# Moving the key operations of an attention loop to other slots

### What does this kernel compute?

```python
lat, ctx = layer_norm(latents), layer_norm(context)
q = heads(lat @ Wq)
k, v = split(ctx @ Wkv)
k1, k2 = halves(heads(k))                       # 32 and 32 of each head's 64
k = concat([k1*cos - k2*sin, k2*cos + k1*sin])
attn = softmax(clip(q @ k.T * 64**-0.5, -11, 11))
out = (attn @ v) @ Wo + bo
```

### What does the change do?

For unit w = u+1, prepared during unit u, the sum of the first half is moved on VectorE from the end of the second slot to between that slot's two chunks, ahead of the second half's two products. ScalarE's cast of the first half is moved from the head of the third slot to the end of the second, and VectorE's low part from behind the third slot's first chunk to ahead of it. For the second half, the cast moves from the head of the last slot to its end, behind both exponentials, and the low part from between the last slot's chunks to behind both of them.

```diff
 # ScalarE
                     if jj == 0 and u > 0:
                         copy_o(u - 1)
-                    if jj == 2 and w < UNITS:
-                        high_k(w, 0)
-                    if jj == 3 and w < UNITS:
-                        high_k(w, 1)
                     if c < ST * UNITS:
                         exp_scores(c)
...
                     if jj == 0 and w < UNITS:
                         high_q(w)
+                    if jj == 1 and w < UNITS:
+                        high_k(w, 0)
+                    if jj == 3 and w < UNITS:
+                        high_k(w, 1)
 # VectorE
                     c = ST * u + 2 * jj + 2
+                    if jj == 2 and w < UNITS:
+                        low_k(w, 0)
                     if c < ST * UNITS:
                         clip_and_sum(c)
-                    if jj == 2 and w < UNITS:
-                        low_k(w, 0)
-                    if jj == 3 and w < UNITS:
-                        low_k(w, 1)
+                    if jj == 1 and w < UNITS:
+                        rope_sum(w, 0)
...
                         if jj == 1:
                             rope_terms(w, 1)
-                            rope_sum(w, 0)
                         if jj == 2:
                             rope_sum(w, 1)
+                        if jj == 3:
+                            low_k(w, 1)
```

### Where does the old version spend its time?

How to read it: one execution, slowest core, us unless ns; L and a number is a source line. 1 busy time by engine, 2 the same in 40 slices (tenths; PEclk the granted TensorE clock), 3 DMA queues, 4 the chain that set the end, 5 groups by cost and what they waited for, 6 DMA issues and landing times.

```text
span 532.3 us, 7171 instructions
## 1 busy us (share of the span) xinstructions
PE 467.5 (88%) x2540; PEld 289.0 (54%) x2540; DVE 426.1 (80%) x710; ACT 230.3 (43%) x320; POOL 35.7 (7%) x46
## 2 busy tenths in 40 slices
PE   0567789898989989898989899898989779999997
PEld 0556455454554545554545545455545356788875
DVE  5967988797988888887979888888879744768876
ACT  1457526446364545464463645454644421443000
POOL 4744600000000000000000000000000000000000
PEclk9769899999999999999999999999999799999999
DMA  8801021111211210131112112101101260000011
GB/s 188 240 18 41 1 64 55 23 40 39 83 39 42 79 41 25 36 95 27 41 38 83 39 42 80 41 25 36 40 22 41 55 223 17 25 0 2 1 39 40
DMA packets 36274, 28.00 MB, mean 53 GB/s; under 512 B 16744, under 2 KB 30064, under 8 KB 36240
## 3 DMA queue, kind: packets, MB, share of 16 engines
q1 hardware_dynamic: 36064, 27.43, 18.7%
q0 software_dynamic: 176, 0.14, 0.2%
HBM read 17.98 MB, written 1.11 MB: 36 GB/s over the span
## 4 chain that ended last, share of the span: by engine, by line
PE 55%; DVE 24%; ACT 6%; issue 6%; SPq 3%; POOL 3%; DMA 3%; ACTq 0%; DVEq 0%
PE psum L983 12%; PE psum L996 11%; PE psum L1123 8%; DVE psum_acc L700 8%; DVE probs L692 7%; ACT probs L470 6%; PE psum L944 5%; PE psum L967 4%; PE psum L927 4%; PE psum L1032 3%; PE psum L1005 3%; PE psum L1039 2%; DVE k_sin L655 2%; DVE k_rot L661 2%; DVE k_rot L656 2%
## 5 line engine op out<-in xcount | busy, mean ns | idle before, releaser
L470 ACT ACTIVATE probs<-psum 128x1024 f32<-128x1024 f32 x128 | 127.8, 1029 | 61.2 <-PE psum L983 61.2
L692 DVE TENSOR_SCALAR probs<-probs 128x1024 f32<-128x1024 f32 x128 | 89.6, 701 | 64.2 <-ACT probs L470 64.1
L996 PE MATMUL psum<-probs,v_sb 128*64 128x512 f32 x512 | 125.4, 611 | 0.0
L700 DVE TENSOR_TENSOR psum_acc<-psum_acc,probs 128x1024 f32<-128x1024 f32 x96 | 118.0, 1230 | 3.3
L983 PE MATMUL psum<-q_hi,k_hi 64*128 64x512 f32 x256 | 59.2, 458 | 31.2 <-DVE k_lo L665 27.1
L451 ACT CAST k_hi<-k_rot 128x512 fp32r<-128x512 f32 x32 | 19.8, 619 | 125.9 <-DVE k_rot L661 125.8
L983 PEld LDWEIGHTS psum<-q_hi,k_hi 64*128 64x128 f32 x256 | 24.5, 187 | 89.5 <-DVE k_lo L665 40.3
L996 PEld LDWEIGHTS psum<-probs,v_sb 128*64 128x64 f32 x512 | 31.3, 137 | 53.9 <-issue 45.2
L983 PE MATMUL psum<-q_hi,k_lo 64*128 64x512 f32 x256 | 51.6, 398 | 0.0
L983 PE MATMUL psum<-q_lo,k_hi 64*128 64x512 f32 x256 | 51.5, 398 | 0.0
L967 PE MATMUL psum<-wv_h,ctxT_h 128*128 128x256 f32 x128 | 39.4, 307 | 0.0
(11 more groups left out here) (139 smaller groups left out, 689.3 us busy)
## 6 DMA issues: line engine op xcount, KB each, us to landing
k_swap<-k_sin SPq DMA_DIRECT2D x128, 64.0 KB, 2.0
rden_b<-rden_scratch SPq DMA_DIRECT2D x32, 128.0 KB, 2.8
attn_T<-in_ctx_dram SPq DMA_DIRECT2D x4, 512.0 KB, 6.9
wqk_raw<-in_L_xattn_Wq_dram SPq DMA_DIRECT2D x8, 256.0 KB, 3.3
wqk_raw<-in_L_xattn_Wkv_dram SPq DMA_DIRECT2D x8, 256.0 KB, 3.5
wv_raw<-in_L_xattn_Wkv_dram SPq DMA_DIRECT2D x8, 256.0 KB, 3.7
W_nat<-in_L_ffn_W_dram SPq DMA_DIRECT2D x1, 2048.0 KB, 11.0
x_sb<-in_x_dram SPq DMA_DIRECT2D x2, 512.0 KB, 4.7
```

What stands on the lines that cost most here:

```text
L470: nc.scalar.activation(probs[:, c % P_SLOTS, :, :], scores[c % 2], ACT.Exp, scale=SCALE).then_inc(exp_done, 1)
L692: nc.vector.tensor_scalar(chunk(c), chunk(c), E_MIN, E_MAX, ALU.max, ALU.min).then_inc(clipped, 1)
L700: nc.vector.tensor_tensor(psum_acc[:, u % 2, :], prev, chunk(c), ALU.add).then_inc(summed, 1)
L996: last = nc.tensor.matmul(o_ps[head_rows(h), :], v_sb[:, u // 2 % 2, j, at + h * DHEAD:at + (h + 1) * DHEAD], probs[:, c % P_SLOTS, h, :], ...
```

### What were the times without the change?

| quantity | before |
|---|---|
| median time | 534.53 us (534.49 to 534.69) |
| the profiled execution's own time | 534.38 us |
| its span in the trace | 532.3 us |
| TensorE busy | 467.5 us (88%) |
| VectorE busy | 426.1 us (80%) |
| ScalarE busy | 230.3 us (43%) |
| idle of TensorE before the first score product (L983, q_hi with k_hi) | 31.2 us |
| of it released by the low part of the keys (L665) | 27.1 us |
| mean granted clock of TensorE | 0.978 |

### What was predicted before the run?

The prediction took TensorE to set the pace, busy 22.62 of 24.33 us with one wait per unit. Removing 1.4 us of wait in each of 15 units saves 21 us, giving 513.5 us, range 508 to 523.

### Faster or slower?

Faster: a run takes 4.7% less time than it did.

The kernel took 509.12 us (median of 4 runs, 507.49 to 512.05) beside 534.61 us for the kernel before; the ratio is 0.9527, 95% interval 0.9482 to 0.9571. The profiled execution took 507.49 us, its span is 505.4 us.

A forecast was written before the change was run, and what follows sets the result against it.

The forecast's parts named there:

- The main cause: Main loop: TensorE sets the pace and waits 1.70 us per unit for the first key half's late low part.
- merely later and harmless: Second key half: its operations become later, but are needed only in the next unit's second slot; no cost counted.
- the sum's new place: VectorE, second slot: first half's sum moves to where a clip stood and could begin near 216.5.
- 0.3 us of wait in each unit: TensorE's wait left per unit, because VectorE will lag in units that also split weights; gain 15 x 1.4 = 21 us.
- Its price of one wait: TensorE, ahead of the next unit's first scores: 1.70 us of waiting, from 221.25 to 222.95.
- the 25.5 of its sum: Attention loop: all 15 of TensorE's waits gone would give 15 x 1.70 = 25.5 us.
- The cost that the prediction foresaw: VectorE, ahead of the moved sum: 1.5 us waiting for swapped products, fitting into 3.7 us idle per unit.
- The rival by which VectorE becomes the pace at 24.6 us a unit: Loop: late swaps stall VectorE with clips queued behind the sum; about 538 us in all; chance of slower 0.04.

### Why was the prediction right, and where it was off?

- The main cause was named rightly: TensorE set the pace of the attention loop, and it stood idle in each unit until VectorE had made the low part of the first key half. That wait was 27.1 us in all before and 0.6 us after, and the unit fell from 24.39 to 22.47 us; 13 units of the trace hold 25.04 us of the span's 26.9 us. After the change TensorE is busy for the whole of these units, and in the unit read here the chain of waits is TensorE alone.
- The prediction credited the first half's three moves together, and called the second half's operations merely later and harmless. The whole gain comes only with both: the first half's moves alone gave 531.43 us (ratio 0.987), the second half's moves alone 535.09 us (0.9951), the whole 509.12 us (0.9527). The waits are in series. Once TensorE reaches the next unit's first scores earlier, it needs the exponential of those scores earlier as well, and in the old order that exponential stood on ScalarE behind the cast of the second half, which waits for VectorE's last sum. With the first half's moves alone TensorE waited 1.90 us in one unit for that exponential, 18.8 us in all where the kernel before had 3.1. The prediction had no term for this.
- Of the first half's three moves the prediction named the sum's new place first. The runs give the leading part to the low part's place: with the low part ahead of the third slot's clip and the second half moved, but the sum and the cast left where they were, the kernel took 511.00 us (0.9541), against 509.56 us (0.9522) for the whole change beside it. With all but the low part's move it took 523.36 us (0.9744). The low part's move alone gave 524.70 us (0.975), and with the earlier sum and cast added to it 531.43 us (0.987): without the second half's moves, those two cost time.
- Mis-sized terms: the prediction left 0.3 us of wait in each unit, 15 x 1.4 = 21 us, and forecast 513.5 us. Almost none was left, 0.6 us in all. Its price of one wait was right: in the 13 units the waits on the low part took 22.1 us, 1.70 us each. The 15 waits together took 27.1 us and not the 25.5 of its sum, since the last of them, behind these units, was one of 3.32 us. A unit gained 1.93 us: 1.71 of idle time, and 0.22 by which TensorE's own busy time shrank (294.89 us in the 13 units before, 292.06 after). The prediction had no term for the second; about half of it is what the second half's moves alone saved (24.39 to 24.27 us a unit), and the rest was not traced.
- The cost that the prediction foresaw came: VectorE waits for the swapped rows at the sum's new place, 15.0 us in 14 waits, 1.07 us each where 1.5 had been estimated. It fits, as forecast, into idle time that VectorE has; TensorE does not wait behind it in the loop (0.5 us, once, in a second profile). In the kernel with the first half's moves alone the same wait (20.1 us) hurt, since the second half's sum, which the exponentials then wait for, comes later by it.
- The rival by which VectorE becomes the pace at 24.6 us a unit did not come: VectorE is busy 21.01 of 23.00 us in the loop.
- On ScalarE the trace shows the order of the program at work: with the first half's moves alone it idled 5.25 us ahead of a cast, and for the last 4.5 us of these the scores for the exponential behind it lay ready. The Trainium skill, page "PSUM — Partial Sum Buffer", section "Engine vs sequencer instructions", says that the queues of ScalarE and VectorE are strictly first in, first out; by that rule an instruction that waits holds up all behind it, and the 5.25 us agree.

Not separated: which of the second half's two moves, the cast or the low part, carries its share; the argument is for the cast, since the exponential stands behind it, and that was only argued from the timeline.

### What carries over to other kernels?

Where the pace-setting engine waits for the last link of a preparation chain, look first at what stands ahead of that link on its own engine: moving one subtraction ahead of a clip and an addition was worth 0.93 us a unit here. Then follow the pace-setting engine to its next need and see whether that comes earlier too: of 24.39 us a unit, the second half's later place saved 0.12 us alone, the first low part's earlier one 0.94, and both together 1.75. An earlier place for an operation that only makes its engine wait is no gain by itself: the earlier sum and cast brought 0.12 us a unit with the other moves in place, and cost 0.47 us (23.45 to 23.92) without the second half's.

### What did the runs show of the hardware?

Behind the 13 units nothing was gained. The DMA of the output weights is issued behind the last unit's small transfers, which wait for VectorE; TensorE reaches its first use earlier and stands idle 7.39 us where it had stood 3.10 us. The 16 matmuls behind it took 6.41 us where they had taken 3.72. The kernel before had a long wait of its own a little earlier in that stretch, for the last unit's low part. Timeline of the kernel before, then of the changed one, TensorE:

```profile
418.19 0.80 PE L983 MATMUL psum<-q_hi,k_hi 64*128 64x512 f32 x2 [3.32 <-DVE k_lo L665]
...
429.06 3.72 PE L1032 MATMUL psum<-wo_sb,attn_T 128*128 128x256 f32 x16 [3.10 <-DMA wo_sb<-in_L_xattn_Wo_dram]
...
399.42 6.41 PE L1033 MATMUL psum<-wo_sb,attn_T 128*128 128x256 f32 x16 [7.39 <-DMA wo_sb<-in_L_xattn_Wo_dram]
```

Busy time and granted clock by stretch (the number behind POOL is the clock), the first row from the kernel before, the others from the changed one:

```profile
418.00:421.00 3.00, 2.81 (x12) 1.84 (x12) 2.69 (x5) 0.36 (x1) 0.00 (x0) 0.50 0.00 0
...
380.00:392.00 12.00, 12.00 (x68) 5.66 (x66) 11.38 (x16) 7.29 (x10) 0.00 (x0) 1.00 0.16 39
399.00:403.00 4.00, 3.58 (x9) 2.86 (x10) 0.00 (x0) 0.00 (x0) 0.00 (x0) 0.50 1.08 357
...
407.00:411.00 4.00, 4.00 (x24) 2.17 (x21) 0.44 (x1) 1.50 (x3) 0.00 (x0) 1.00 0.01 4
```

In the changed kernel the granted clock was 1.00 (2.4 GHz) with TensorE busy from 380 to 392 us, 0.50 (1.2 GHz) just behind the 7.39 us of idle time, and 1.00 again at 407 us. The Trainium skill, page "TensorE: Matmul & The Clock Gate", Part 1, names the same two states for an idle and a busy array; the trace agrees with 0.50 and 1.00. The waits of 1.7 us inside the loop of before cost no clock: it was 1.00 in the stretch from 130 to 380 us of both kernels. The wait of 3.32 us behind it did, with 0.50 from 418 to 421 us, while the one of 3.10 us ahead of the output weights did not: the 16 matmuls took their 3.72 us. In a second profile of the changed kernel the idle time was 7.62 us and the 16 matmuls took 5.31 us, so what such a gap costs varies from run to run. An earlier load of the output weights wasn't tried.
